# A two-layer interaction network on eight cores: slab 1's fields written from another queue, and three shifts in the order of the early steps

### What does this kernel compute?

```python
e = stack([tbl_f[ids[:, f]] for f in range(32)], axis=1)      # (1024, 32 fields, 32 dims)
x0 = prev = e
for W in (filter_0, filter_1):                                # 32*32 -> 128, then 32*128 -> 128
    z = einsum('bhd,bmd->bhmd', x0, prev).reshape(b, h * m, d)
    prev = relu(einsum('bpd,pn->bnd', z, W[0]))
    outs.append(prev)
z = sum(concatenate(outs, axis=1), axis=-1)                   # (1024, 256)
h = maximum(concatenate([z, dense_ctx], 1) @ W_top1 + b_top1, 0)
h = maximum(h @ W_top2 + b_top2, 0)
y = h @ W_top3
```

### What was edited?

Four things change. GpSimd, not SyncE, issues the two writes of slab 1's fields, after its gathers for that slab and ahead of those of slab 2. The high and low split of slab 1's last block stand at steps 20 and 21 where they stood at 22 and 23. The first piece of W1 is read once the folded filter of layer 1 has come, where it waited for the first half of slab 0's gathers; ScalarE makes the high blocks 4 and 5 after it finishes the second half of layer 1 of slab 0 and not before, and VectorE makes low block 7 at step 3 where it made it at step 1. The fourth window of slab 3 is multiplied at step 56, where it was at 58.

```diff
@@ EARLY_LEAD
-    1: LEAD | NO_TURN | {"x0": [22], "pairs": [20, 18, 16, 14, 12], "last high": [10], "last low": [9],
+    1: LEAD | NO_TURN | {"x0": [22], "pairs": [20, 18, 16, 14, 12], "last high": [12], "last low": [11],
                          "layer 1": [16, 14, 12, 10, 7], "finish": [5], "low": [4], "sum": [-17]},
...
-    3: LEAD | NO_TURN | {"pairs": [50, 46, 42, 38]},
+    3: LEAD | NO_TURN | {"pairs": [50, 46, 42, 40]},
...
-W1_HIGH = [0, 2, 6]
+W1_HIGH = [0, 2, 4, 6]
...
-W1_LOW_AT = {1: [6, 7]}
+W1_LOW_AT = {1: [6], 3: [7]}
@@ SyncE
-            sp.wait_ge(gathered_half[0], 16 * HALF_GATHERS)
+            sp.wait_ge(fold_loaded, 16 * 2)
             read_w1(0)
...
-                if has_last(n):
+                if has_last(n) and n > EARLY:
                     write_fields(n)
@@ GpSimd
+            def write_first_fields():
+                pool.wait_ge(gathered[EARLY], 16 * SLAB_GATHERS)
+                for copy in range(2):
+                    rows = scratch[EARLY, copy * FIELDS:(copy + 1) * FIELDS, :]
+                    nc.gpsimd.dma_start(rows.rearrange("f (r g d) -> r f g d", r=GATHER_ROWS, d=DIM),
+                                        land[:, EARLY * SLAB_GATHERS:(EARLY + 1) * SLAB_GATHERS, :]
+                                        ).then_inc(scratch_written[EARLY], 16)
...
                 gather(SLAB_GATHERS + i)
+            write_first_fields()
             for i, step in enumerate(GATHER_AT):
@@ ScalarE
             finish_first(HALVES - 1)
+            for k in range(W1_HIGH[HALVES], W1_HIGH[HALVES + 1]):
+                round_w1(k)
```

### Where does the old version spend its time?

One profiled execution on the slowest core, in us unless ns is written; L12 is line 12 of the kernel. 1 busy time (PEld: TensorE's weight loads), 2 busy tenths in 40 slices (PEclk: granted clock), 3 DMA queues, 4 the chain that ended last, 5 costly groups with the idle time before them and its releaser, 6 DMA issues.

```text
span 243.1 us, 3847 instructions; the slowest of 8 cores (239.4 to 243.1 us)
## 1 busy us (share of the span) xinstructions
PE 231.7 (95%) x995; PEld 178.6 (73%) x995; DVE 187.5 (77%) x589; ACT 173.8 (71%) x607; POOL 167.7 (69%) x178
## 2 busy tenths in 40 slices
PE   7798989699999799999999999999999999999996
PEld 7565656477787567887788768877788678888885
DVE  0575897599589994989997876989696738698971
ACT  2067964398589757996699768985899569988622
POOL 5633699867884979689898785395819672968740
PEclk9979999799999999999999999999999999999999
DMA  4465666279892799557945679254505533455200
GB/s 94 100 152 177 131 195 162 85 165 260 202 256 47 146 258 279 114 101 140 267 88 92 131 148 285 44 109 84 98 16 109 106 67 67 89 97 114 49 0 4
DMA packets 14657, 31.16 MB, mean 128 GB/s; under 512 B 2425, under 2 KB 4762, under 8 KB 14634
## 3 DMA queue, kind: packets, MB, share of 16 engines
q0 software_dynamic: 5056, 15.21, 33.9%
q1 hardware_dynamic: 9578, 15.69, 21.7%
HBM read 15.29 MB, written 0.92 MB: 67 GB/s over the span
## 4 chain that ended last, share of the span: by engine, by line
PE 77%; DVE 9%; DMA 5%; issue 4%; ACT 3%; POOL 1%; DVEq 0%
PE mix L998 21%; PE mix L1000 21%; PE mix L999 21%; PE layer_ps L977 10%; DVE prod L816 4%; DMA land<-in_table,idx 2%; ACT prod L639 2%; DMA prod<-in_w 2%; DVE w_lo L716 2%; POOL land L508 1%; DVE pairs L765 1%; PE layer_ps L980 1%; DMA ids_sb<-in_ids_t 1%; PE mix L1042 1%; PE mix L1083 1%
## 5 line engine op out<-in xcount | busy, mean ns | idle before, releaser
L639 ACT ACTIVATE prod<-mix,x 128x128 f32<-128x128 f32 x492 | 136.3, 390 | 34.8 <-PE mix L1000 33.0
L816 DVE SCALAR_TENSOR_TENSOR prod<-mix,x,prod 128x128 f32<-128x128 f32 x404 | 110.5, 341 | 30.2 <-ACT prod L639 19.7
L998 PE MATMUL mix<-w_hi,cur_hi 128*128 128x512 f32 x256 | 113.1, 442 | 3.1 <-DVE w_lo L716 1.7
L1000 PE MATMUL mix<-w_hi,cur_lo 128*128 128x512 f32 x256 | 100.6, 393 | 0.0
L999 PE MATMUL mix<-w_lo,cur_hi 128*128 128x512 f32 x256 | 100.6, 393 | 0.0
L998 PEld LDWEIGHTS mix<-w_hi,cur_hi 128*128 128x128 f32 x256 | 48.5, 190 | 21.1 <-issue 5.9
L999 PEld LDWEIGHTS mix<-w_lo,cur_hi 128*128 128x128 f32 x256 | 48.6, 190 | 15.6 <-issue 6.7
L1000 PEld LDWEIGHTS mix<-w_hi,cur_lo 128*128 128x128 f32 x256 | 48.3, 189 | 10.6
L549 POOL DMA_DIRECT2D prod<-prod x28 | 25.7, 918 | 35.3 <-DVE prod L816 27.9
L558 POOL TENSOR_TENSOR part<-prod 128x512 f32<-128x512 f32 x28 | 44.2, 1578 | 3.6 <-DMA prod<-prod 3.6
L508 POOL DMA_INDIRECT land<-in_table,idx x32 | 34.2, 1068 | 16.4 <-PE mix L1000 7.4
(11 more groups left out here) (74 smaller groups left out, 124.9 us busy)
## 6 DMA issues: line engine op xcount, KB each, us to landing
prod<-prod POOLq DMA_DIRECT2D x28, 512.0 KB, 4.9
window<-fields_scratch SPq DMA_DIRECT2D x28, 256.0 KB, 5.5
prod<-in_w SPq DMA_DIRECT2D x4, 512.0 KB, 6.2
base<-fields_scratch SPq DMA_DIRECT2D x7, 256.0 KB
top<-in_top SPq DMA_DIRECT2D x2, 512.0 KB, 7.5
fields_scratch<-land SPq DMA_DIRECT2D x14, 64.0 KB
base_last<-fields_scratch SPq DMA_DIRECT2D x12, 64.0 KB, 3.9
window_last<-fields_scratch SPq DMA_DIRECT2D x12, 64.0 KB, 3.6
```

Source lines behind the costliest of these rows:

```text
L639: op = nc.scalar.activation(prod[:, tile % PROD_TILES, i, cols], mix[(n * STEPS + s) % MIX_BANKS][:, cols], ACT.Copy, scale=scale_of(n, j, h))
L816: nc.vector.scalar_tensor_tensor(so_far, mix[(n * STEPS + s) % MIX_BANKS][:, cols], scale_of(n, j, h), so_far, ALU.mult, ALU.add).then_inc ...
L998: nc.tensor.matmul(bank[:], hi, w1_hi[:, cols], start=True, stop=False)
L1000: nc.tensor.matmul(bank[:], lo, w1_hi[:, cols], start=False, stop=True).then_inc(mix_done, 1)
```

### What were the times without the change?

| | value |
|---|---|
| median of 3 runs | 244.75 us (244.33 to 244.94) |
| the profiled execution | 245.01 us |
| its span on the slowest core (core 1) | 243.1 us |
| spans of the eight cores | 239.4 to 243.1 us |
| TensorE busy | 231.7 us (95%) |
| VectorE, ScalarE, GpSimd busy | 187.5, 173.8, 167.7 us |
| mean granted TensorE clock, core 1 / core 7 | 0.986 / 1.000 |

### What did the forecast say?

TensorE, busy for 95% of the span, was taken as the bound, so only filling its holes counts: 1.9 + 0.5 + 0.2 - 0.3 + 1.2 - 1.0 = 2.5 us gained, giving 242.2 us, range 239.8 to 244.4 us.

### Did it help?

Run time went down by 0.6%.

With the change the kernel takes 243.5 us as a median of 9 runs, against 245.22 us for the kernel before in the same measurement. The ratio is 0.994 with a 95% interval of 0.9912 to 0.9967, so it is faster by about 1.5 us. The forecast had 2.5 us. The profiled execution, with 241.92 us and a longest span of 240.0 us, is the fastest of the nine; the span averaged over the eight cores and all nine runs is 239.85 us.

The account below looks back on a forecast made before the run.

Parts of the forecast that it names:

- the write from GpSimd: Slab 1's field writes: removes no wait for the gathers, may come later and hold the next gathers back; perhaps 0.3 us lost.
- The hole before slab 1's last block: TensorE's 2.1 us wait in slab 1's layer 1 nearly closes with the split two steps sooner: some 1.9 us gained.
- 0.5 us of clock: Half-clock stretch behind that hole: about 1.4 us back on this core, 0.5 us counted for the slowest core.
- Slab 3's window product: VectorE's 2.43 us product should miss GpSimd's addition two steps sooner; 1.2 of TensorE's 1.4 us hole near 80 us counted.
- Slab 2's last windows: Asked for only from 50.15 us, by gathers not sooner; VectorE would wait with TensorE 3 us ahead: 1.0 us taken back.
- W1's order: At W1, blocks 4 to 6 about 1 us sooner, block 7 some 0.3 us later: gain 0 to 0.5, counted 0.2.

Follow-up runs that it names:

- the wait alone: Full change with SyncE issuing slab 1's writes again while GpSimd still waits for the gathers; median 242.49 us, ratio 0.9913 to the kernel before.

### Why was the prediction right in its direction and wrong in its size?

The measured gain, 1.5 us, is the gain of the two moved leads (slab 1's split and slab 3's fourth window product, each two steps sooner), about 2.9 us, less 1.3 to 1.7 us that it costs when GpSimd issues slab 1's write. These figures are spans averaged over the cores: before 241.2 us, with the two leads alone 238.3, with the full change 239.85, with the full change but SyncE's write 238.1, with the leads and GpSimd's write 239.7. They come from three measurements, in two of which the kernel before was timed with its spans, at 241.2 and 240.9 us; so differences of 0.3 us between them say nothing. W1's new order moves the end by 0.2 us, sooner in one pair of kernels and later in the other.

- **The step that failed: the write from GpSimd, put at perhaps 0.3 us lost, cost 1.3 to 1.7 us.** The forecast looked at when the write would land and at the gathers behind it. The write itself came little later: slab 1's base was asked for 0.2 to 0.5 us later than with SyncE's write, as a mean over the cores. What the forecast left out is that GpSimd also adds up products in the same queue. The issue takes 1.47 us, and the first addition starts at 30.1 us where it started at 28.3 (28.5 with the wait alone). A later addition then falls on the low split, for which TensorE waits: it took 2.0 us on average against 1.0, and the steps between 22 and 25 took 3.4 us with the write and 2.7 without it, in both pairs of kernels. In one pair the first window product is hit too (1.5 us against 0.8, and steps 12 to 16 took 0.8 us more); in the pair with W1's old order it isn't (0.1 us). The gathers did move as well: slab 2's last one was issued 1.5 to 2.8 us later, slab 2's last windows were asked for 1.0 to 1.6 us later, and steps 32 to 49 took 0.4 to 0.6 us more. With GpSimd's wait kept but the writes issued from SyncE, the mean span was 238.0 us, so the order of waiting isn't the cause. In all, the way from step 12 to step 80 took 1.7 and 1.4 us more with the write in the two pairs of traces; how much of it is owed to the later additions and how much to the later gathers is not measured apart, beyond these stretches.
- **The hole before slab 1's last block, 1.9 us and 0.5 us of clock: right in sum.** With the leads alone the stretch from step 22 to step 32 is 2.3 us shorter as a mean over the cores. No run parts the hole from the clock. On the slowest core before, TensorE had stood still for 2.1 us and then ran at a granted clock of 0.50; after, the clock there is 1.00. Three of the eight cores showed 0.50 in a stretch behind this hole before, and none after. In the full change step 32 came only 1.8 us sooner, for the reason above.
- **Slab 3's window product, 1.2 of 1.4 us: mechanism right, size not settled.** It took 2.43 us beside GpSimd's addition and 0.68 us two steps sooner, and the stretch from step 64 to 80 shrank by 1.7 us as a mean over the cores. But with slab 1's split moved alone, the product missed the addition on two of eight cores by itself, and adding the second move then shortened the mean span by only 0.5 us (238.8 to 238.3, standard error 0.2).
- **Slab 2's last windows, 1.0 us given back: right in kind.** VectorE waits 2.4 us on average for them where it waited 0.1, and 1.5 us with the leads alone. Between steps 32 and 64 TensorE loses 1.3 us with the full change and 0.7 us with the leads alone. That PSUM's six banks and VectorE's idle time further on take up the rest of the wait is likely, but not shown.
- **W1's order, 0.2 us: not to be told from nothing at the end, and wrong inside.** Low block 7, now behind step 3's products, was to come 0.3 us later; instead the way from step 6 to step 7 took 2.0 us where it took 0.8, and averaged over the cores TensorE's wait for W1 grew from 1.2 to 1.6 us. The gain of 1 us for blocks 4 to 6 isn't steady: from step 0 to step 6 it took 5.7 us before and 5.1 us with the full change, but 5.1 us also with the two leads and GpSimd's write and W1's order as before. Putting block 7 back took 0.9 us off the way to step 7, and all of it was gone by step 16. That the forecast's 0.2 us lies near the end result is luck.

The forecast time, 242.2 us, was set against 244.75 us; in the longer measurement the kernel before itself reads 245.22 us, which is 0.5 us of the 1.3 us between forecast and result.

The Trainium skill, in "SBUF — State Buffer", section "SBUF: two separate sides", says that a GpSimd operation that reads SBUF and a VectorE operation with two SBUF inputs take one shared port pair as an "exclusive lock": whichever starts first has it for the whole instruction, and the other waits. The traces agree where the addition came first: the product ends 0.55 us after it (1.28 us addition, 1.68 us product), and VectorE's scaled products from PSUM, with one SBUF tensor, take 0.34 us each both during an addition and outside one. They also agree where the product came first and GpSimd was idle (at most 0.69 us). They don't where the product came first while GpSimd was issuing a transfer: in the kernel before, slab 3's product began 0.25 us before the addition and still outlasted it. The Trainium skill, in "DMA: Bandwidth & Descriptors", section "SWDGE vs HWDGE vs iDMA", says that a transfer issued from GpSimd has its descriptors computed by code on that engine; here it was 1.47 us for two writes of 64 KB.

### What carries over to other kernels?

A transfer moved to another engine's queue costs that engine its issue time, and everything behind it in program order shifts: ask which of those later instructions shares something with an engine on the critical path. Where VectorE combines two SBUF tensors while GpSimd adds, write down both timelines and look at which starts first; a shift of 1 to 2 us in either can be worth as much as the wait that is being mended. A wait put into a queue that would have idled there anyway cost nothing here (a mean span of 238.0 us against 238.1), while 1.47 us of issuing behind it did. And when several small moves are made at once, time them apart: here two of the four made the gain and one took half of it away.

### What did the runs show of the hardware that was not expected?

- VectorE's products and splits with two SBUF inputs took 0.68 us when no GpSimd addition was near, and up to 2.44 us beside one. Over the eight cores of the kernel before, of the full change and of the full change with SyncE's write, the ones that outlasted an addition ended a median of 0.55 us after it, with 90% of them between 0.55 and 0.63 us.
- Which of the two starts first does not settle it when GpSimd is issuing a transfer. On core 5 of the full change the low split began 0.49 us before the addition and still ended after it (40.59 and 41.08 us), while GpSimd was issuing a gather from 40.12 to 41.06 us. Over the traces of all eight kernels, 210 products and splits began less than 0.6 us before an addition. Of the 90 that found GpSimd idle, none took over 0.69 us. Of the 120 that began during one of GpSimd's issues of a transfer, 37 outlasted the addition, 38 took 0.8 to 1.2 us, and 45 were not held up. What decides between these three is open.
- A write whose issue starts at 21.2 us from GpSimd let the windows be asked for at 24.9 us, 3.7 us later (core 5). From SyncE it was 19.06 to 22.43 us, 3.4 us. GpSimd's queue did not make the transfer itself quicker.
